# Attention units taken in pairs, an earlier load of the gate weights, and the last products and stores reordered, in an adaLN block on eight cores

### What is the reference?

```python
# x: (2, 1024, 512) f32; 16 heads of 32; mod = 6 rows of 512 for each batch, from silu(c) @ wmod
h = layernorm(x) * (1 + ca) + sa
x = x + ga * attention(h)      # q, k, v = h @ Wqkv.T; attn = softmax(q k^T / sqrt(32)); (attn v) @ Wproj.T + bproj
h = layernorm(x) * (1 + cb) + sb
x = x + gb * ffn(h)            # down(silu(gate(h)) * up(h)), int32 weights less 128, a scale for each output row
```

### Which lines change?

- **Start.** TensorE's stretch of keep-clock products no longer waits for x and has 9 in place of 14 in its second part; the transposes of chunk 0 come one place later, and short keep-clock groups lie between. The low part of the Q weights moves from GpSimd to VectorE, GpSimd makes only V's, and not before VectorE has finished the low parts of chunk 0. VectorE's statistics of chunk 1 come after the K uses. The ones rows of batch 1 are written by ScalarE at the start, not by two memsets of GpSimd between the stages.
- **Weights.** The chunk buffers are split by slot, so that the gate weights can be loaded where slot 0 lay, once V of chunk 2 is done (by ScalarE's queue). The 24 conversions are spread from unit 1 on. Three of the four high and low parts of Wproj are made before the units.
- **Units.** They are taken two at a time: both `scores`, the rounds, both `pv`, then `den`. Only the very last pair is direct; GpSimd sums 15 pairs, not 12. Two rounds more lie in the projections and 14 in the units (16 before). Group 0's maxima are turned into S, not M; those of the others at unit 4 of a group, not 6, and VectorE copies them, not ScalarE. Contexts are scaled and split at other units, and GpSimd scales bproj and sd.
- **End.** For the third gate tile the two waits for the bank are gone; the last down products go by token tile; the last additions and the stores go by half rows (4 stores, 2 before).

Left out of the diff: the renaming of tiles by slot and part, new semaphores, `scale_rows` of VectorE (removed).

```diff
@@ -69,7 +69,7 @@
 PIECES = 8
-PIECES_IN = {u: 1 for u in range(NKT, NKT + 2 * PIECES)} | {3 * NKT: 2, 3 * NKT + 1: 3, 3 * NKT + 2: 3}
+PIECES_IN = {u: 1 for u in (*range(1, NKT + 4), *range(NKT + 6, 2 * NKT + 3), 3 * NKT - 2)} | {3 * NKT - 1: 2, 3 * NKT: 2, 3 * NKT + 1: 2, 3 * NKT + 2: 1}
 assert sum(PIECES_IN.values()) == 3 * PIECES
@@ -80,23 +80,27 @@
              ("Q", 2, 0): 3, ("V", 2, 0): 5, ("V", 2, 1): 5, ("S", 2, GA): 1, ("S", 2, GB): 1, ("K", 3, 0): 1,
-             ("K", 3, 1): 2, ("V", 3, 0): 6, ("P", 3, CB): 1, ("V", 3, 1): 6, ("P", 3, SB): 1}
+             ("K", 3, 1): 2, ("V", 3, 0): 6, ("P", 3, CB): 2, ("V", 3, 1): 6, ("P", 3, SB): 2}
...
-STATS_AT = (None, ("Q", 0, 0), ("V", 1, 0))
-NORM_AT = (("K", 0, 1), ("K", 1, 0), ("V", 1, 1))
+STATS_AT = (None, ("V", 0, 0), ("V", 1, 0))
+NORM_AT = (("Q", 0, 0), ("K", 1, 0), ("V", 1, 1))
 FIRST_TURN = ("K", 3, 0)
-TURN_AT = NKT - 2
-
-WP_HI_AT = (1, 2, 3, 4)
-WP_LO_AT = (3, 3, 4, 5)
-
-STEP_ROUNDS = (2, 2, 2, 2, 2, 2, 0, 0) + (2, 2, 0, 0, 0, 0, 0, 0)
+TURN_AT = NKT // 2
+
+INVERT_AT = (NKT, 5, 5, 3)
+HIGH_AT = {2 * NKT - 1: 0, 3 * NKT - 1: 1, 4 * NKT - 2: 2}
+LOW_AT = {2 * NKT: 0, 3 * NKT: 1, 4 * NKT - 1: 2}
+
+WP_HI_AT = {1: NG - 1}
+WP_LO_AT = {2: NG - 1}
+
+STEP_ROUNDS = (2, 0, 2, 0, 2, 0, 0, 0) + (2, 0, 2, 0, 0, 0, 0, 0) + (2, 0, 2, 0, 0, 0, 0, 0)
 assert sum(ROUNDS_IN.values()) + sum(STEP_ROUNDS) == NG * ROUNDS
@@ -154,12 +158,18 @@
     xin, _ = place("xin", [P, 2, CT, D], FP32)
-    hT_hi, _ = place("hT_hi", [P, 2, KT, CH], FP32R)
-    hT_lo, at_lo = place("hT_lo", [P, 2, KT, CH], FP32R)
-
-    hT_full, _ = place("hT_full", [P, 2, KT, CH], FP32, at=at_lo)
-    w_hi, _ = place("w_hi", [P, 3, KT, KV], FP32R)
-    w_lo, _ = place("w_lo", [P, 3, KT, KV], FP32R)
+
+    hT_hi, hT_lo, hT_full, w_hi, w_lo = [], [], [], [None] * 3, [None] * 3
+    for slot, parts in ((0, (1,)), (1, (0, 2))):
+        hT_hi.append(place(f"hT_hi{slot}", [P, KT, CH], FP32R)[0])
+        t, at = place(f"hT_lo{slot}", [P, KT, CH], FP32R)
+        hT_lo.append(t)
+        hT_full.append(place(f"hT_full{slot}", [P, KT, CH], FP32, at=at)[0])
+        for part in parts:
+            w_hi[part] = place(f"w_hi{part}", [P, KT, KV], FP32R)[0]
+            w_lo[part] = place(f"w_lo{part}", [P, KT, KV], FP32R)[0]
+        if slot == 0:
+            first_end = mark[0]
     gates, at_gates = place("gates", [P, 2, D], FP32)
...
@@ -305,7 +317,7 @@
-        return 2 * j % NKT == NKT - 2
+        return j == PAIRS - 1
...
@@ -393,7 +409,6 @@
         sp.wait_ge(use_done, len(USES))
-        sp.dma_start(ffn_raw[0][:, :], wg).then_inc(ffn_loaded[0], 16)
         sp.dma_start(ffn_raw[1][:, :], wu).then_inc(ffn_loaded[1], 16)
@@ -413,9 +428,11 @@
         if_wide(sp, reload_weights)
-        sp.wait_ge(y_ready[0], 1)
-        sp.dma_start(out[0:P, :], yy[:, 0, :]).then_inc(stored, 16)
-        sp.wait_ge(stored, 16 * OT)
+        for half in range(2):
+            columns = slice(half * D // 2, (half + 1) * D // 2)
+            sp.wait_ge(y_ready[0], half + 1)
+            sp.dma_start(out[0:P, columns], yy[:, 0, columns]).then_inc(stored, 16)
+        sp.wait_ge(stored, 16 * 2 * OT)
...
@@ -533,10 +550,6 @@
                     wait_queries(pe, b)
-            if n == TURNED:
-
-                pe.wait_ge(mrow_ready, 1)
-
             wait(pe, max_done, n - 1)
@@ -545,11 +558,15 @@
-            pe.wait_ge(max_done, rounds)
-            wait(pe, mrow_ready, g)
+            if g == 0:
+                pe.wait_ge(hT_full_ready, NCH * KT)
+                pe.wait_ge(hT_hi_ready, NCH * KT)
+            else:
+                pe.wait_ge(max_done, rounds)
+                wait(pe, mrow_ready, g)
             for r in range(HG * OT):
                 h, qt = r // OT, r % OT
-                mm = pe.transpose(M[0:1, r // 4, r % 4 * P:(r % 4 + 1) * P], nmax[:, g % 2, h, qt:qt + 1], ident[:, :])
+                mm = pe.transpose(turned_m(g)[0:1, r // 4, r % 4 * P:(r % 4 + 1) * P], nmax[:, g % 2, h, qt:qt + 1], ident[:, :])
             mm.then_inc(m_turned, 1)
...
@@ -633,52 +653,50 @@
         pe.wait_ge(selectors_ready, 2)
-        pe.wait_ge(x_loaded[0], 16)
-        keep_clock(14, M[:, 0, 0:P])
+        keep_clock(9, M[:, 0, 0:P])
         for ch in range(NCH):
...
                 project(USE_AT[use])
-                if use == ("S", 0, CA):
+                if use in (("P", 0, CA), ("S", 0, CA)):
+                    keep_clock(2, M[:, 0, 0:P])
+                if use == ("P", 0, SA):
                     turn_x(0, range(2))
-                if use == ("P", 0, SA):
+                if use == ("S", 0, SA):
                     turn_x(0, range(2, KT))
-                if use == ("S", 0, SA):
-                    keep_clock(4, M[:, 0, 0:P])
+                    keep_clock(2, M[:, 0, 0:P])
                 if use in TURN_X:
...
                 if use == FIRST_TURN:
-                    turn_m(0, TURNED)
+                    turn_m(0, 0)
         pe.wait_ge(hT_hi_ready, NCH * KT)
-        for u in range(UNITS):
+        for u in range(0, UNITS, 2):
             g, kt = u // NKT, u % NKT
-            rounds = rounds_of(u)
-            if kt > 0 or g == 0:
-                scores(u)
-                for n in rounds[:1]:
-                    max_scores(n)
+            rounds = [*rounds_of(u), *rounds_of(u + 1)]
+            if kt == 0 and g > 0:
+
+                pv(u - 2)
+            scores(u)
+            scores(u + 1)
+            for n in rounds:
+                max_scores(n)
             if u == 2:
...
             if u >= 2:
-                pv(u - 2)
-            if kt == 0 and g > 0:
-
-                scores(u)
-                for n in rounds[:1]:
-                    max_scores(n)
-            for n in rounds[1:2]:
-                max_scores(n)
-            if u >= 4 and u % 2 == 0:
+                if kt > 0 or g == 0:
+                    pv(u - 2)
+                pv(u - 1)
+            if u >= 4 and not direct((u - 4) // 2):
                 den((u - 4) // 2)
-            for n in rounds[2:]:
-                max_scores(n)
+            if kt == 0 and g > 0 and direct(u // 2 - 1):
+                den(u // 2 - 1)
             if u in PROJ_AT:
...
             if kt == TURN_AT and g + 1 < NG:
-                turn_m(g + 1, rounds.start)
+                turn_m(g + 1, rounds_of(u + 1).stop)
         pv(UNITS - 2)
@@ -748,9 +766,9 @@
             for ht in range(2, HT):
-                wait(pe, silu_done, ht - 1)
+                wait(pe, silu_done, ht - 1 if ht > 2 else 0)
                 gate_up(ht, gate_w, gate_bank(ht)).then_inc(gate_done, 1)
-                wait(pe, gated_ready, ht - 1)
+                wait(pe, gated_ready, ht - 1 if ht > 2 else 0)
                 gate_up(ht, up_w, up_bank(ht)).then_inc(up_done, 1)
@@ -763,9 +781,7 @@
             for tt in range(OT):
-                down(HT - 1, tt, (0,))
-            for tt in range(OT):
-                down(HT - 1, tt, (1,)).then_inc(down_done, 1)
+                down(HT - 1, tt).then_inc(down_done, 1)
@@ -779,10 +795,13 @@
         nc.scalar.activation(cond[:, :, 0:B], cond_in[:, :, :], ACT.Silu).then_inc(cond_ready, 1)
+        for g in range(NHG, NG):
+            nc.scalar.activation(k_stack[g // NHG][STACK:STACK + 1, g % NHG, :, :],
+                                 ones[STACK:STACK + 1, 0:1].unsqueeze(2).broadcast_to([1, HG, SEQ]), ACT.Copy).then_inc(late_ones_ready, 1)
...
             act.wait_ge(w_loaded[part], 16)
-            nc.scalar.activation(w_hi[:, part, :, :], w_raw[:, part, :, :], ACT.Copy).then_inc(w_hi_ready[part], 1)
+            nc.scalar.activation(w_hi[part][:, :, :], w_raw[:, part, :, :], ACT.Copy).then_inc(w_hi_ready[part], 1)
...
@@ -827,10 +846,15 @@
-        def copy_m(g):
-            act.wait_ge(m_turned, g + 1)
-            nc.scalar.activation(q_stack[g // NHG][STACK:STACK + 1, g % NHG, :, :].rearrange("p h t -> p (h t)"),
-                                 M[0:1, :, :].rearrange("p h t -> p (h t)"), ACT.Copy).then_inc(mrow_ready, 1)
+        def copy_first_m():
+            act.wait_ge(m_turned, 1)
+            nc.scalar.activation(q_stack[0][STACK:STACK + 1, 0, :, :].rearrange("p h t -> p (h t)"),
+                                 S[0:1, 0:2, :].rearrange("p h t -> p (h t)"), ACT.Copy).then_inc(mrow_ready, 1)
+
+        def high_proj(part):
+
+            act.wait_ge(wp_gated, 1)
+            nc.scalar.activation(wp_hi[:, part, :], wp_raw[:, part, :], ACT.Copy).then_inc(wp_hi_ready, 1)
@@ -855,10 +879,16 @@
                 if use == FIRST_TURN:
-                    copy_m(0)
+                    copy_first_m()
+                if use == ("V", 3, 1):
+                    for part in range(NG - 1):
+                        high_proj(part)
                 if use == ("V", 3, 0):
...
+                if use == ("V", 2, 1):
+
+                    act.dma_start(ffn_raw[0][:, :], wg).then_inc(ffn_loaded[0], 16)
                 behind = USES[USE_AT[use] - 1]
@@ -878,14 +908,9 @@
             if u in WP_HI_AT:
-
```

(119 more changed lines are left out.)

5 lines of the change are left out of this document (removed).

### Where does the old version spend its time?

The page is one execution under the profiler, slowest core; times in us unless marked ns, Lnnn a source line. Parts: engine busy times, 40 slices in busy tenths (PEclk is TensorE's granted clock), DMA queues, the critical chain, the costliest instruction groups (busy, mean ns, idle before and its releaser), DMA issues.

```text
span 210.8 us, 4549 instructions; the slowest of 8 cores (207.5 to 210.8 us)
## 1 busy us (share of the span) xinstructions
PE 194.1 (92%) x1476; PEld 149.1 (71%) x1476; DVE 132.7 (63%) x260; ACT 90.4 (43%) x133; POOL 104.5 (50%) x91
## 2 busy tenths in 40 slices
PE   5989779989999999899999999999999989999960
PEld 5967459968767997686664555556656788999940
DVE  5541997939977587767786299799923883111150
ACT  2013821531932653314395757687366053322210
POOL 7720376704650475069996769377644232222230
PEclk9999999999999999999999999999999999999995
DMA  4999994987975696319299980692000000000002
GB/s 65 306 295 324 358 336 112 233 173 213 214 236 188 135 219 164 131 22 224 58 232 307 331 325 10 222 319 111 0 3 0 3 3 0 3 0 0 3 5 103
DMA packets 8633, 31.54 MB, mean 150 GB/s; under 512 B 2080, under 2 KB 3104, under 8 KB 6816
## 3 DMA queue, kind: packets, MB, share of 16 engines
q1 hardware_dynamic: 6512, 27.80, 44.2%
q0 software_dynamic: 1024, 2.62, 5.8%
q10 hardware_dynamic: 1072, 0.80, 1.5%
HBM read 22.82 MB, written 0.52 MB: 111 GB/s over the span
## 4 chain that ended last, share of the span: by engine, by line
PE 78%; DVE 7%; issue 4%; DMA 3%; SPq 3%; ACT 2%; POOL 0%; DVEq 0%; ACTq 0%; POOLq 0%
PE S L565 9%; PE A L578 8%; PE S L721 8%; PE M L541 8%; PE M L630 5%; PE M L731 5%; PE A L594 4%; PE A L461 3%; DMA k_stack<-stage 3%; PE A L426 3%; PE A L452 3%; PE A L454 3%; PE A L453 3%; PE S L446 3%; SPq L279 3%
## 5 line engine op out<-in xcount | busy, mean ns | idle before, releaser
L965 DVE TENSOR_REDUCE half_max<-M 128x1 f32<-128x512 f32 x64 | 42.9, 688 | 18.3 <-PE M L541 17.2
L878 ACT ACTIVATE probs<-S 128x1024 f32<-128x1024 f32 x32 | 32.6, 1026 | 15.6 <-PE S L565 9.9
L1227 POOL TENSOR_TENSOR psum<-probs 128x1024 f32<-128x1024 f32 x12 | 28.6, 2382 | 15.0 <-ACT probs L878 14.6
L541 PE MATMUL M<-k_stack,q_stack 96*128 96x512 f32 x64 | 27.3, 429 | 1.3 <-DVE half_max L965 1.3
L565 PEld LDWEIGHTS S<-q_stack,k_stack 97*128 97x128 f32 x128 | 17.9, 188 | 9.2 <-issue 8.6
L565 PE MATMUL S<-q_stack,k_stack 97*128 97x256 f32 x128 | 22.5, 298 | 0.2
L1041 DVE TENSOR_SCALAR_CACHE_REDUCE ffn_w_r<-ffn_int 128x704 fp32r<-128x704 uint32 x24 | 20.1, 880 | 0.3 <-DMA ffn_int<-wd 0.3
L578 PE MATMUL A<-probs,v 128*32 128x256 f32 x256 | 19.6, 389 | 0.0
L721 PEld LDWEIGHTS S<-xs,ffn_w_r 128*128 128x128 f32 x144 | 18.3, 190 | 1.2 <-issue 0.5
L721 PE MATMUL S<-xs,ffn_w_r 128*128 128x256 f32 x144 | 18.7, 282 | 0.4 <-ACT gsil L904 0.4
L541 PEld LDWEIGHTS M<-k_stack,q_stack 96*128 96x128 f32 x64 | 12.0, 188 | 9.8 <-issue 9.4
(11 more groups left out here) (136 smaller groups left out, 389.9 us busy)
## 6 DMA issues: line engine op xcount, KB each, us to landing
wmod_sb<-wmod SPq DMA_DIRECT2D x6, 1024.0 KB, 10.8
xin<-x SPq DMA_DIRECT2D x4, 1024.0 KB, 10.2
k_stack<-stage SPq DMA_DIRECT2D x32, 128.0 KB, 4.0
ffn_int<-wg SPq DMA_DIRECT2D x1, 2816.0 KB, 14.5
ffn_int<-wu SPq DMA_DIRECT2D x1, 2816.0 KB, 21.3
ffn_int<-wd SPq DMA_DIRECT2D x1, 2816.0 KB, 13.1
k_stack<-stage POOLq DMA_DIRECT2D x16, 128.0 KB, 3.8
wp_raw<-wproj SPq DMA_DIRECT2D x1, 1024.0 KB, 7.3
```

The source lines that it names most:

```text
L541: pe.matmul(M[:, n % 2, :], q_stack[b][0:STACK, hg, h, qt * P:(qt + 1) * P], k_stack[b][0:STACK, hg, h, half * BANK:(half + 1) * BANK], st ...
L878: nc.scalar.activation(probs[:, u % PSLOTS, :, :].rearrange("p h t -> p (h t)"), S[:, u % 2 * 2:u % 2 * 2 + 2, :].rearrange("p h t -> p (h ...
L965: nc.vector.tensor_reduce(half_max[:, g, h, qt, half:half + 1], M[:, n % 2, :], AX.X, ALU.max).then_inc(max_done, 1)
L1227: nc.gpsimd.tensor_tensor(psum2[:, j % 2, :, :], probs[:, 2 * j % PSLOTS, :, :], probs[:, (2 * j + 1) % PSLOTS, :, :], ALU.add).then_inc(p ...
```

### How fast was the old version?

| | |
|---|---|
| time, median of 3 | 211.32 us (211.25 to 211.67) |
| the profiled execution | 212.42 us, its span 210.8 us on the slowest core |
| spans of the cores | 207.5 to 210.8 us |
| granted TensorE clock, core 0 | 0.989 on the mean, 1.00 in each 10 us up to 200 |
| busy | PE 194.1 us (92%), VectorE 132.7, ScalarE 90.4, GpSimd 104.5 |
| chain that ended last | PE 78%, VectorE 7%, issue 4%, DMA 3%, DMA issue of SyncE 3%, ScalarE 2% |
| DMA | 31.54 MB, 111 GB/s of HBM over the span |

### What was expected?

TensorE was taken to bound the kernel (78% of the last-ending chain), except in the first 30 us, where it waits for the modulation and VectorE. Terms 3.0 + 4.0 + 1.3 + 0.5 + 0.7 - 1.0 = 8.5 us gave 202.8 us, range 199.8 to 206.5.

### Faster or slower?

The edit saved 3.2% of the run time.

The kernel after took 204.95 us (median of 4, 203.68 to 206.12), the kernel before 211.50 us beside it (median of 4, 211.25 to 211.88): ratio 0.968, 95% interval 0.964 to 0.971. That is 6.6 us faster; 8.5 us had been forecast, and the time lies in the range. The profiled execution of after took 203.68 us, its slowest core 202.1 us.

What follows compares the result with a forecast made beforehand.

Steps and rivals of the forecast that it cites:

- pairing term: Units: a second group of the same kind adds only 0.43 us; 0.24 + 0.14 us for each of 16 pairs, about 4 us.
- Fewer den groups: Units: three den groups of 0.43 us drop out on TensorE, 1.3 us saved.
- GpSimd's extra work at pairs 7 and 11: Units: 2.5 us each, stalling exp and then TensorE; about 1 us together given back.
- The start: First 30 us: fewer keep-clock products, later transposes and low parts without overlap, less some lost again; 3.0 us in all.
- The low parts: Start, VectorE: two took 3.49 us while GpSimd worked on the weights; without that overlap another 1 us saved.
- The earlier first product: Start, TensorE: five fewer keep-clock products free 1.5 us, later transposes take about 1 us from the path to first hT_full.
- the way to be slower: GpSimd paces units at over 3 us a pair, early gate load delays keys' restacking: together 212.5 us; slower given 0.03.
- The moved rounds: Units: two rounds moved and an easier entry into the units give 0.5 us, an estimate.
- The end: End of kernel: 0.7 us, 0.4 for the dropped wait, 0.3 for order and halved stores, a guess.

### Why was the prediction right on the whole, and where it was not?

**The main cause.** The gain of 6.6 us comes from the 32 attention units: their stretch fell from 64.4 to 58.5 us on the mean of the cores, and with the units one at a time again, all else as changed, it took 63.7 us. So 5.2 of these 5.9 us hang on pairing. A group of scores (the products of one unit) behind the 32-column pv products took 0.67 us, and a second one right behind it adds 0.47, as two took 1.14; a pv behind scores took 0.57 us and a second one adds 0.43, as two took 1.00. That is 0.34 us for each of 16 pairs, 5.4 us in all. The Trainium skill, "TensorEngine Tiling (Array Packing)", Key Properties, says that a change of the tiling mode drains TensorE; the trace agrees, as the 0.20 and 0.14 us fall away wherever two groups of one form follow each other.

**What made pairing pay.** The prediction added the parts of the change as if each stood by itself. Pairing alone in the kernel before lengthened the units to 70.1 us (68.6 us on the one core whose granted clock did not fall) and the kernel by 2.9%; without pairing the rest of the change shortened them only by 0.7 us (64.4 to 63.7). The gain is one of both together. Pairing leaves TensorE no other work between a pair's four rounds, and none between the turn of the maxima and the next group's scores: each exposed VectorE or ScalarE. Turned two units earlier and copied by VectorE, the maxima were off the path and pairs took 65.2 us; with two rounds to a pair as well they took 67.2 us, as VectorE's queue of weight conversions and row scaling then made the last maximum 5.6 us late and the clock fell behind it. Of the rest of the way to 58.5 us, 1.9 us are the early load with the conversions from unit 1 on (measured by putting both back) and 0.55 us the three den groups. Most of what remains should be the scaling on GpSimd, since VectorE's scaling was 3.4 us of that wait, but this was not shown by a run of its own. The prediction had counted these moves as nothing or as a cost and did not see that pairing by itself loses time; in this step its number held because the change had all of them, and that is luck.

**The size of the pairing term.** Forecast 4 us, measured 5.2 us with the rest in place. The saving for each pair had been put at 0.24 + 0.14 us, as the second scores were taken at the 0.43 us of a second pv, where they took 0.47; and from the 6.1 us that this makes for 16 pairs 2 us were taken off for rounds between the groups. That was too much: only 7 of the 16 pairs have rounds, and the 5.2 us are close to the full 5.4.

**Fewer den groups, and GpSimd.** For three more pairs of units GpSimd makes the sum, so that TensorE has one den group for each in place of two. Forecast 1.3 us saved and 1 us paid for GpSimd's extra work. With the three den groups put back the units grew by 0.55 us, so some 0.75 us had been paid back, near the 1 us forecast. The forecast put it down to GpSimd's extra work at pairs 7 and 11; that at pair 11 stood in the kernel before too. What the trace shows is one wait of ScalarE of 1.6 to 1.7 us for GpSimd's sum, gone with the groups put back; in the units of the slowest core TensorE waited 0.6 us for exp.

**The start: the step that failed.** Forecast was 3.0 us. The first K product came 1.4 us earlier, the first round 1.0 us, and the first scores of the units 0.1 us (103.20 to 103.11 us). The low parts got shorter as foreseen: VectorE's fell from 3.49 to 1.29 us for two, and with TensorE's old start put back the way from the first K product to the first round took 24.8 us on every core against 25.3 before, 0.5 us less where 1 us was forecast. The earlier first product was 1.4 us of the 2.5 us forecast for it. And the way from there to the units was not bound by TensorE alone, for whose losses the forecast took off only 0.5 us. On five of eight cores TensorE then waited for the restacked queries (up to 1.9 us), and on seven for the last keys (0.4 to 1.3 us). With the old start the first scores came 0.8 us later, so TensorE's start is worth 0.8 us there; with the gate weights loaded late they came 1.1 us earlier, at 102.0 us on the mean, and no core waited for the keys. The early load of 2.8 MB delays the last keys (the longest took 6.0 to 6.8 us from issue to landing, 4.7 to 5.0 with the late load). The same load lets the conversions spread, worth 1.9 us in the units: it is a trade, and the prediction had only named its cost, as the way to be slower. In the time of the slowest core nothing came of the trade: with load and conversions put back the kernel took 205.17 us, against 204.95.

**The moved rounds.** Forecast 0.5 us with an easier entry. They set the wait for the last keys ahead of the units, and the stretch from the first round to the units grew by 0.9 us, 0.7 of it even where the gate weights came late and no core waited for the keys. With both rounds back in the units, four of them in one pair, the first scores came 0.4 us earlier on the mean, but the units took at least 60.2 us and the kernel 208.9 us. So the move did not lose on balance; its own worth is not settled, since four rounds to a pair cost time by themselves.

**The end.** Forecast 0.7 us. The dropped waits and the order of the down products gave 0.4 us (35.18 to 34.80 us), as forecast. The halved last additions and stores gave 1.3 us on the mean where 0.3 was guessed, and about 2.2 us on the three cores that were the slowest before. There ScalarE's store of 256 KB took 4.6 to 4.9 us to land and SyncE's 2.5 to 2.7; four stores of 128 KB take 1.8 to 2.5 us. How many cores have so slow a store differs: in four more traces with the two old stores the end took 5.7 to 6.2 us on the mean, and with the four it took 5.0 to 5.1 us in all six, so the gain is 0.7 to 1.3 us. The page before, from issue to landing on its core, and after:

```profile
out<-yy SPq DMA_DIRECT2D x1, 256.0 KB, 2.6
out<-yy ACTq DMA_DIRECT2D x1, 256.0 KB, 4.8
```

```profile
out<-yy SPq DMA_DIRECT2D x2, 128.0 KB, 1.8
out<-yy ACTq DMA_DIRECT2D x2, 128.0 KB, 2.0
```

Which part of this is the size and which the earlier first half was not separated.

**The 2 us between 8.5 and 6.6.** The differences of the stage means of the two profiled executions add up to 7.7 us. But the one of the kernel after was the quickest of its four, and that of the kernel before (212.42 us) was slower than the four timed beside the kernel after (211.25 to 211.88). In the slowest execution of the kernel after, 206.12 us, six cores took 200.1 to 202.2 us and two took 204.4 and 204.5 us, with mean granted clocks of 0.982 and 0.974. These executions have no trace, but traced ones of neighbours do: on three cores, two with TensorE's old start and one with the den groups put back, a wait for the last keys of 1.4 to 1.7 us was followed by about 7 us near half clock, and the units took 2.1 to 2.3 us more. That the kernel's own spread has this cause fits the numbers and the narrow spread with late gate weights (204.66 to 205.54 us, no wait for the keys), but was only inferred.

### What carries over to other kernels?

Where products of different tile forms alternate, group those of one form: each change of form cost 0.14 to 0.20 us here. But first see what stood between the old groups and hid the other engines, and clear it, or the grouping costs more than it gives. And an early gain counts only as far as the next wait for a transfer: follow it mark by mark, on all cores.

### What did the runs show of the hardware that was not expected?

- **A short stand can cost more than itself.** After waits for the last keys of 1.4, 1.5 and 1.7 us on three cores the granted clock fell to about 0.5 for some 7 us (2.2 us lost), and for as long in the kernel before with pairs, two rounds to a pair and the early turn, on all cores, as TensorE stood 5.6 us without the maxima. On two cores waits of 1.6 and 2.1 us at the same place left it at 1.00, so it doesn't follow each time. The Trainium skill, "TensorE: Matmul & The Clock Gate", Part 1, has the throttled state as the default, which activity releases; the traces agree in that each fall to 0.5 came behind idle time of TensorE.
- **And a clock of 0.81 behind full work.** In the profiled execution of the kernel after the granted clock was 0.81 from about 32 to 36.5 us on the four cores of one die, and TensorE had been busy there without a gap just before. It costs little: the core among them that did not wait for the queries took 25.1 us from the first K product to the first round, and the two others that did not wait took 24.8 us. No other profiled execution shows it.
- **VectorE beside GpSimd.** The scaling of bproj took VectorE 2.79 us where GpSimd was at work on its sums (the kernel of the 5.6 us wait), and 0.69 us in the kernel before, where GpSimd stood still just then; two low parts took 3.49 us beside GpSimd's and 1.29 us without.
- **Stores.** Of two stores of 256 KB issued at nearly the same time, ScalarE's took some 2.2 us longer to land than SyncE's on three cores of one die of the kernel before, and 0.2 to 0.8 us longer on the others. In four more traces with these stores it took 4.3 to 4.8 us on none, one or three cores, of either die, and 2.8 to 3.4 us on the rest.
